# A selective-state mixer in blocks of 256 tokens: work of neighbouring blocks interleaved, norms applied in PSUM, rows redistributed by TensorE

### What does this kernel compute?

```python
x = x + mixer(layernorm(x)); x = x + ffn(layernorm(x))          # x: 2048 tokens x 128
# mixer: 32 heads, 8 values and 32 states per head
value = silu(conv(W_in x));  gate = W_in x;  dt, kd per head and token
bc = (W_bc @ value).reshape(T, H, 4, N)                         # Bz, Bx, Cz, Cx
bc = bc / (sqrt(sum(bc * bc, axis=-1)) + 1e-8)
def step(z, s):                                                 # one token
    S = 1 / (1 + dt*k + dt*dt*A)
    z = S * (z - dt*A*s + dt*Bz*u)
    s = s + dt*z + dt*Bx*u
    y = Cz @ z + Cx @ s
out = W_out @ ((y + skip*value) * silu(gate))
```

### Which lines change?

The program of each engine is laid out anew. The products of a block's first half run at the end of the block before, behind that block's first scores, and the products of its second half run in the recursion, behind the second scores and the local outputs of the preceding block. W_bc is not held but streamed through a ring of four tiles. The norms' scales are spread by a 32-bit product from one 32-partition quadrant, and applied in PSUM. The pieces for `ub` and `kin` change partitions through products with the identity. The running products are made in place, within the block before. The second scores of the preceding block are masked ahead of step ten of the recursion.

```diff
 # TensorE
+            def scale(b, k):                      # pick is 0/1, f32
+                rows = slice(32 * q, 32 * q + 32)
                 for g4 in range(4):
-                    mm = pe.matmul(slot(SLOT[k])[:, TB * g4:TB * g4 + TB], sel3[:, rows:rows + P],
-                                   rt3[:, 2 * gh + q // 2, :], start=True, stop=True)
+                    mm = pe.matmul(slot(k % 2)[:, TB * g4:TB * g4 + TB], pick[rows, P * g4:P * g4 + P], rt[rows, gh, :],
+                                   start=True, stop=True)
...
+            def own_values(b):
+                pe.wait_ge(vt_ready, b + 1)
+                for gh in range(2):
+                    for r in range(4):
+                        for j in range(4):
+                            g4 = (j + r) % 4
+                            col = CH * DH * (4 * gh + g4)
+                            mm = pe.matmul(ps[32 * j:32 * j + 32, 2, col:col + CH * DH],
+                                           ident[:, 32 * g4:32 * g4 + 32], VT[:, gh, :, DH * j:DH * j + DH],
+                                           start=True, stop=True)
...
+                pe.wait_ge(kraw_ready, 2 * b + gh + 1)          # in chunk_inputs
+                by_group = ps[:, 6, :].rearrange("p (a g d) -> p a g d", g=4, d=DH)
+                for r in range(4):
+                    for j in range(4):
+                        g4 = (j + r) % 4
+                        mm = pe.matmul(by_group[32 * j:32 * j + 32, :, g4, :], ident[:, 32 * g4:32 * g4 + 32],
+                                       kraw[:, :, DH * j:DH * j + DH], start=True, stop=True)
...
+            def first_half(b, before):
+                dt_rows(b)
+                if before:
+                    chunk_inputs(b - 1, 1)
+                    scores(b - 1, 1)
+                    outputs_local(b - 1)              # waits for both masks of b - 1
...
+                dt_inner(b)
+                products(b, 1)                        # 8 units, with sums of squares
+                own_values(b)
+                scale(b, 0)
+                scale(b, 1)
+                if before:
+                    outputs_state(b - 1, {4: lambda: scale(b, 2), 7: lambda: scale(b, 3)})
...
+            def second_half(b, before, after):
+                gate(b)
+                if before:
+                    projection(b - 1)
+                if after:
+                    value(b + 1)
+                    d_rows(b + 1)                     # its second part waits for x1_ready, b
+                scale(b, 4)
+                chunk_inputs(b, 0)
+                scale(b, 5)
+                scores(b, 0, {4: lambda: scale(b, 6)})
+                scale(b, 7)
+                if after:
+                    pe.wait_ge(gm_ready, 2 * b + 1)
+                    products(b + 1, 0)
 # ScalarE
+            def next_block(b):
+                products_turned(b)
+                rows_out(b, 0, 0, 4)
+                inverse_products(b)
+                rows_out(b, 0, 4, 8)
+                roots(b, 0)
 # VectorE
+            def operands(b, gh, after_e=lambda: None, after_t=lambda: None, after_scale=lambda: None):
+                step(slot(0), raw[:, 0, gh], slot(0))
+                step(A, A, steps(pd, gh, 0))
+                step(over_time(E[:, 1, gh]), A, steps(S[:, 0], gh, 0))
+                step(over_time(E[:, 0, gh]), A, steps(S[:, 1], gh, 0))
+                after_e()
+                step(slot(1), raw[:, 1, gh], slot(1))
+                step(over_time(T0), B, steps(Z[:, 0], gh, 1))
+                step(over_time(T1), B, steps(Z[:, 1], gh, 1))
+                after_t()
+                step(slot(0), raw[:, 3, gh], slot(0))
+                step(over_time(raw[:, 3, gh]), A, steps(S[:, 0], gh, 1))
+                step(slot(1), raw[:, 2, gh], slot(1))
+                step(over_time(raw[:, 2, gh]), A, steps(S[:, 1], gh, 1))
+                after_scale()
+                step(B, B, steps(pi, gh, 1))
+                step(over_time(C[:, 0, gh]), B, steps(Z[:, 0], gh, 1))
+                step(over_time(C[:, 1, gh]), B, steps(Z[:, 1], gh, 1))
...
-            own = {12: turn_values, 15: lambda b: row_scales(b, 0)}
-            last = {1: lambda b: input_moves(b - 1), 3: lambda b: mask_scores(b - 1, 1), 9: lambda b: gated(b - 1)}
...
-            with dve.Fori(1, NB) as b:
-                coefficients(b, lambda b: mask_scores(b - 1, 0))
-                recursion(b, {**own, **last})
-                operands(b, lambda b: (residual(b - 1), skipped(b)))
+            def block_steps(b, before, after):
+                def between_blocks():
+                    if before:
+                        gated(b - 1)                  # waits for outputs_state(b - 1)
+                def scores_in():
+                    mask_scores(b, 0)
+                hooks = {2: lambda b: row_scales(b, 0), 13: turn_values}
+                if before:
+                    hooks[9] = lambda b: mask_scores(b - 1, 1)
+                coefficients(b)
+                recursion(b, hooks)
...
+                operands(b, 0, after_t=between_blocks, after_scale=lambda: turn_b(b, 0))
+                if before:
+                    residual(b - 1)
+                skipped(b)
+                row_scales(b, 1)
+                operands(b, 1, after_e=(lambda: running_products(b + 1)) if after else (lambda: None), after_t=scores_in)
+                turn_b(b, 1)
 # GpSimd
+                pool.tensor_tensor(C[:, 0, gh], C[:, 0, gh], raw[:, 3, gh], ALU.add).then_inc(ec_pool, 1)
+                pool.tensor_tensor(C[:, 1, gh], C[:, 1, gh], raw[:, 2, gh], ALU.add).then_inc(ec_pool, 1)
 # tiles
-        w_bc = sb("w_bc", [P, 2, NQ * NH * NS])
+        w_ring = sb("w_ring", [P, 4, 2 * 4 * P])
```

More of the change, by code:

```diff
@@ L140, in mixer_kernel @@
         C_rows = C[:, :, :, :].rearrange("p k h (g l c) -> p k (h g) c l", l=L, c=CH)
-        sq = C[:, :, 1]
+        T0, T1 = (AB[:, 0].rearrange("p l a -> p (l a)")[:, HU * i:HU * i + HU] for i in range(2))
         VD = E[:, 1, 1, 0:HU // 2]
@@ L197, in mixer_kernel @@
         x4_ready = sem("x4_ready")
-        coef_mm = sem("coef_mm")
+        x4b_ready = sem("x4b_ready")
+        w_slot = [sem(f"w_slot{i}") for i in range(4)]
+        d_mm = sem("d_mm")
+        dt_mm = sem("dt_mm")
+        gate_mm = sem("gate_mm")
+        ub_mm = sem("ub_mm")
+        kin_mm = sem("kin_mm")
+        local_mm = sem("local_mm")
         d_out = sem("d_out")
@@ L259, in mixer_kernel @@
         REC = 2 * 2 * M
-        EH = 9
+        EH = 14
         EC = 2 * EH
[L262 to L269, removed]
+        EP = 8
+        OPERAND = (0, 1, 3, 2)
+        FREE = (None, None, 4, 7, 11, 14, EH + 4, EH + 7)
         PRO_XN = 2 * TT + 2 + 1
@@ L308, in _, with weights @@
             xtiles = a["x"].rearrange("(b i p) d -> b p i d", i=2, p=P)
+            def weights(b, gh):
+                for q in range(4):
+                    k = 4 * gh + q
+                    if not isinstance(b, int) or 16 * b + 2 * k > 6:
+                        sp.wait_ge(w_mm, 16 * b + 2 * k - 6)
+                    sp.dma_start(w_ring[:, q, :], a["w_bc"][k]).then_inc(w_slot[q], 16)
+            weights(0, 0)
             x4_blocks, x4b_blocks = (a[n].rearrange("p (b t) -> b p t", t=TB) for n in ("x4", "x4b"))
@@ L323, in residual_rows, with steps_of @@
             def residual_rows(b):
-                sp.wait_ge(x_loaded, 16)
                 sp.wait_ge(x1_ready, b + 1)
                 sp.dma_start(xt[:, :, :], xtiles[b]).then_inc(xt_loaded, 16)
-            residual_rows(0)
[L329 to L333, removed]
+            def steps_of(b):
+                sp.wait_ge(d_mm, 2 * b)
+                sp.dma_start(x4[:, :], x4_blocks[b]).then_inc(x4_ready, 16)
+                sp.wait_ge(x4_stored, 64)
+                sp.wait_ge(dtv_mm, b)
+                sp.dma_start(x4b[:, :], x4b_blocks[b]).then_inc(x4b_ready, 16)
+            sp.wait_ge(x4_stored, 64)
+            weights(0, 1)
+            steps_of(1)
+            weights(1, 0)
+            residual_rows(0)
+            with sp.Fori(1, NB - 1) as b:
+                weights(b, 1)
+                steps_of(b + 1)
+                weights(b + 1, 0)
                 residual_rows(b)
-            sp.wait_ge(w_mm, 8 * NB)
+            weights(NB - 1, 1)
+            residual_rows(NB - 1)
+            sp.wait_ge(w_mm, 16 * NB)
             sp.dma_start(w1, a["w1"]).then_inc(ffn_w, 16)
@@ L392, in scale @@
[L392 to L403, removed]
+                    mm.then_inc(dt_mm, 1)
@@ new lines, in dt_inner, with products, sums @@
+            def dt_inner(b):
+                pe.wait_ge(coef_used, 10 * b + 10)
+                for half in range(2):
+                    mm = pe.matmul(ps[:, 3, TB * half:TB * half + TB], sel_in[:, P * half:P * half + P], x4b[:, :],
+                                   start=True, stop=True)
+                mm.then_inc(dtv_mm, 1)
+            def products(b, gh):
+                def sums(u):
```

(215 more changed lines are left out.)

408 lines of the change are left out of this document (174 added, 234 removed).

### Where does the old version spend its time?

How to read it: one execution, slowest core, us unless ns; L and a number is a source line. 1 busy time by engine, 2 the same in 40 slices (tenths; PEclk the granted TensorE clock), 3 DMA queues, 4 the chain that set the end, 5 groups by cost and what they waited for, 6 DMA issues and landing times.

```text
span 1206.5 us, 37203 instructions
## 1 busy us (share of the span) xinstructions
PE 794.7 (66%) x15792; PEld 617.3 (51%) x15792; DVE 941.4 (78%) x1879; ACT 537.9 (45%) x1005; POOL 444.1 (37%) x517
## 2 busy tenths in 40 slices
PE   2429553896359773895459783796449773695488
PEld 2326443665357553664347562564347563563366
DVE  5668797959796797949797697958887697958851
ACT  2246334563525434554535534454435534364043
POOL 2000651335250560426350570516441560516540
PEclk9769775996569875797659875897659975797579
DMA  6100000000000000000000000000000000000001
GB/s 228 58 1 1 7 2 3 3 0 14 2 4 1 12 4 3 2 1 14 2 4 1 1 15 2 3 1 14 2 4 2 1 13 3 3 1 25 3 4 36
DMA packets 10179, 15.05 MB, mean 12 GB/s; under 512 B 2080, under 2 KB 8368, under 8 KB 9616
## 3 DMA queue, kind: packets, MB, share of 16 engines
q1 hardware_dynamic: 10000, 12.45, 3.2%
HBM read 9.77 MB, written 2.49 MB: 10 GB/s over the span
## 4 chain that ended last, share of the span: by engine, by line
PE 34%; DVE 30%; issue 17%; ACT 9%; POOL 8%; DMA 1%; DVEq 0%; POOLq 0%; SPq 0%; ACTq 0%
PE ps L420 18%; PE ps L433 9%; DVE C L1000 5%; DVE pi L911 3%; DVE raw L1000 3%; ACT pd L659 3%; DVE raw L993 3%; ACT pi L663 3%; DVE E L1024 2%; POOL st_all L834 2%; DVE raw L901 2%; ACT vb L748 2%; POOL st_all L829 2%; POOL raw L809 2%; DVE pi L927 2%
## 5 line engine op out<-in xcount | busy, mean ns | idle before, releaser
L420 PE MATMUL ps<-V,w_bc 128*128 128x256 f32 x1024 | 235.2, 384 | 23.5 <-DVE AB L931 23.5
L479 PE MATMUL ps<-C,raw 32*32 32x32 f32 x8192 | 139.1, 235 | 130.1 <-issue 68.5
L420 PEld LDWEIGHTS ps<-V,w_bc 128*128 128x128 f32 x1024 | 191.1, 191 | 59.1 <-issue 34.1
L479 PEld LDWEIGHTS ps<-C,raw 32*32 32x32 f32 x8192 | 128.9, 138 | 145.3 <-issue 144.8
L803 POOL TENSOR_TENSOR E<-raw,ZS 128x1024 f32<-128x1024 f32 x16 | 54.2, 3385 | 366.6 <-DVE raw L1000 366.6
L953 DVE TENSOR_TENSOR rec_t<-AB,ZS 128x128 f32<-128x128 f32 x512 | 149.5, 331 | 0.7
L957 DVE TENSOR_TENSOR ZS<-ZS,rec_t 128x128 f32<-128x128 f32 x512 | 147.5, 327 | 0.6
L748 ACT ACTIVATE vb<-raw 32x128 f32<-32x128 f32 x256 | 78.6, 307 | 150.1 <-POOL raw L837 96.2
L693 ACT ACTIVATE C<-ps 128x1024 f32<-128x1024 f32 x64 | 65.5, 1024 | 148.2 <-PE ps L420 148.0
L993 DVE TENSOR_TENSOR raw<-raw,ps 128x1024 f32<-128x1024 f32 x64 | 76.4, 1214 | 69.8 <-PE ps L406 69.7
L497 PE MATMUL ps<-ub,E 128*32 128x32 f32 x2048 | 33.9, 242 | 136.7 <-DVE raw L1052 68.7
(11 more groups left out here) (158 smaller groups left out, 1670.2 us busy)
## 6 DMA issues: line engine op xcount, KB each, us to landing
w_bc<-in_w_bc SPq DMA_DIRECT2D x2, 2048.0 KB, 10.6
x_scratch<-raw SPq DMA_DIRECT2D x1, 1024.0 KB, 3.9
xt<-in_x SPq DMA_DIRECT2D x8, 128.0 KB, 4.0
out_y<-C SPq DMA_DIRECT2D x4, 256.0 KB, 2.3
x<-x_scratch SPq DMA_DIRECT2D x7, 128.0 KB, 2.9
coef<-in_sel SPq DMA_DIRECT2D x1, 512.0 KB, 5.1
w_conv<-in_conv_w SPq DMA_DIRECT2D x1, 512.0 KB, 4.5
w_bc<-in_w SPq DMA_DIRECT2D x2, 256.0 KB, 2.7
```

The lines of the kernel that those rows point to most:

```text
L420: mm = pe.matmul(slot(k % 2)[:, TB * g4:TB * g4 + TB], w_bc[:, half, col:col + P], V[:, half, :], start=(half == 0), stop=(half == 1))
L479: mm = pe.matmul(ps[rows, 4 + bank, L * m:L * m + L], EF[comp][rows, gc, :], C_rows[rows, comp, gc // CH, gc % CH, :], start=(comp == 0), ...
```

### How long did it take before?

| What | Value |
|---|---|
| median of 3 runs | 1210.91 us (1210.85 to 1211.7) |
| the profiled execution, time and span | 1208.41 us, 1206.5 us |
| TensorE matmul busy, VectorE busy | 794.7 us (66%), 941.4 us (78%) |
| ScalarE busy, GpSimd busy | 537.9 us (45%), 444.1 us (37%) |
| mean granted TensorE clock | 0.772 of full |
| VectorE L957, the second instruction of the recursion | x512, 147.5 us, mean 327 ns |
| VectorE L993, scaling with the norms | x64, mean 1214 ns, 69.8 us idle before, for TensorE L406 |
| VectorE L920, coefficient alpha | 24.4 us idle before, for ScalarE L659 |
| ScalarE L663, the inverse running products | 3.76 us, behind a table load of 1.28 us |
| TensorE L497, one half's chunk inputs | x128 in 4.6 us, 455.8 to 460.4 us |
| ScalarE L748, spreading one chunk's state | x4 in 1.28 us |

### Faster or slower?

Run time went up by 14.8%.

The kernel with the change takes 1391.52 us (median; 1387.77 to 1394.17) against 1211.31 us before on the same chip: 1.148 times the time, 95% interval 1.145 to 1.151. The profiled execution took 1392.39 us with a span of 1390.4 us.

The account below looks back on a forecast made before the run. TensorE's estimated 129 us of work a block nearly fills the old period, so its waits count; the cycle sums to 157 us, 20 above now, over seven passes less overlap about +110 on 1211: forecast 1320 us, range 1225 to 1385.

Parts of the forecast that it names:

- A block's new cycle sums to 157 us, 20 above now: Whole block: its stretches in order, from the mask to the second scores' mask, sum to 157 us, 20 above now.
- The stretch of VectorE's first operand half: VectorE's first operand half, with the wait for the state outputs, down to the second row scales: 30 us.
- from the last product to the coefficients: Step rows, between the next block's first products (27 us) and the coefficients (10 us): 1 us.
- the stretch with the second half's products: Mask, local outputs, half the products (22.2 us), turned values and first scale: 33 us.
- the recursion up to the mask: VectorE reaches the mask hook after nine double steps of 2.6 or 2.3 us, plus row scales: 25 us.
- the first scores with their mask: First scores with a scale inside, and mask: 18 us of the block's cycle.
- Over seven passes less some overlap, about +110 us: Whole kernel: the cycle's 20 us excess over seven block passes, less some overlap, adds about 110 us.
- Eight scales cost 14.7 us a block for 5.8: TensorE's 32-bit scales: 64 instructions of 0.23 us a block, 14.7 us for 5.8 now.
- The identity products add 10 us: TensorE's products with the identity add an estimated 10 us to its work in a block.
- 129 us of TensorE work: TensorE's estimated work in a block, 129 us, nearly fills the old period, so every wait of TensorE counts.
- VectorE needs 25 us to the mask hook, the scores are ready after 15, so 10 us of TensorE waits: Second scores ready near 15 us into the recursion, mask hook reached after 25; TensorE waits about 10 us.
- The way to the other side: Overlapping small products, cheaper scales: VectorE's 104 us of work sets a period near 130; kernel 1155 us; faster: chance 0.15.

### Why the direction was right and the size too small

The main cause: the new layout hangs the pass over a block on TensorE, which got more to do and meets its own results late. The two largest costs are the step rows `dt_rows`, for which VectorE's coefficients wait, placed behind the next block's first products in TensorE's order (placed inside those products, with nothing else altered, the kernel took 1304.9 instead of 1391.5 us) and the 32-bit scales (with one product each, rounded to bf16, it took 1313.2 us). With both altered so and the skip product moved forward it took 1206.2 us, level with the kernel before, 1210.5 us. The 119 us of work that VectorE lost show up as waiting: 64.8 us of a pass instead of 25.8.

- "A block's new cycle sums to 157 us, 20 above now." The sum came out nearly right, 161.8 us for the block in the middle against 137.3 before, but by luck: its terms were off both ways. The stretch of VectorE's first operand half took 36.2 us for 30, and from the last product to the coefficients it took 7.9 us where the step rows were put at 1, most of it the 7.0 us that TensorE stood still at the head of its loop. Against that, the stretch with the second half's products took 29.5 us for 33, the recursion up to the mask 22.2 for 25, and the first scores with their mask 15.7 for 18. The seven passes from the first block's coefficients to the eighth's took 1082.0 us against 941.0, 141 us more, which is the 20 us by seven.
- "Over seven passes less some overlap, about +110 us." This is the step that failed. Seven times 20 us is 140; the 20 us were already a difference of whole passes, and no row stood behind taking 30 us off for overlap. And the two ends of the program were put at nothing: counted at VectorE's second coefficient instruction, the product of the running products and their inverses, the first block is 26.4 us later (101.3 instead of 74.9 us), since `dt_rows` stands behind the first products there too, and from the last block's to the end it takes 16.4 us longer (207.0 instead of 190.6). The sum 141.0 + 26.4 + 16.4 us is the difference of the two spans, 183.9 us, up to rounding. The discount and the ends are the whole miss of 71.5 us. The sum carried through would have given about 1350 us for the passes alone; the measured 1391.5 us lies 6.5 us above the upper bound of 1385. The 26.4 us fell to 17.6 with `dt_rows` inside the products, and the 16.4 us to 1.1 with the mask at step six and bf16 scales together: the ends carry, at least in part, the same costs as the passes.
- "Eight scales cost 14.7 us a block for 5.8." Too small: 23.7 us in the profiled pass. The price of 0.23 us an instruction held where the products stood just ahead (1.99 us for 8), but the scales between the state outputs take 3.77 us for the same 8, behind short instructions and waits; the granted clock is 0.50 while they run, the 1.2 GHz level.
- "The identity products add 10 us." Too large: 3.0 + 1.7 = 4.7 us a pass. "129 us of TensorE work": 117.8 us busy, to which 14 us come in which TensorE stood still and the profile shows nothing that it waited for.
- "VectorE needs 25 us to the mask hook, the scores are ready after 15, so 10 us of TensorE waits." VectorE started the recursion at 554.8 us and reached the mask after 22.2 us, and the scores were ready after 9.4; TensorE waited 14.0 us. Masking at step six instead took 35 us off (1356.1 us). But the same wait fell to 1.3 us with the mask at step ten, once `dt_rows` ran earlier. The step number is not a cost of its own; it is late only when the recursion starts as late as the scores do.
- Missed: TensorE's 9.6 us ahead of `d_rows`. A single buffer of values ties it to VectorE's skip product. With that product moved forward the wait was 1.5 us, and the kernel 17 us faster (1374.8 us).
- The way to the other side, VectorE with 104 us of work setting a pass of 130 us: VectorE did 97.0 us of work and waited for the other 64.8 us of the pass, and the scales came dearer and not cheaper.

What stays open: why the mask at step six and the bf16 scales together give 125 us where the single ones give 113, and how the last 6 us between their pass (143.6 us) and that of the kernel before divide. What ends TensorE's stop at the head of its loop, and how much of the 87 us came from getting `dt_rows` ahead of it, is open too; no run isolates any of these. And the scales that cost TensorE little were rounded to bf16: the kernel before spread unrounded ones as bf16 products in three parts, 46.7 us for the whole kernel, and no run put that way into the new layout.

### What carries over to other kernels?

When work moves from a busy engine to another that is nearly as busy, add up the other's whole pass first, its waits with it. Here TensorE's +23.6 us of work in a pass came with a pass longer by 24.5 us, but the work alone does not set the pass: with `dt_rows` earlier TensorE did 118.1 us of work in a pass, not less, and the pass took 147.7 us instead of 161.1. In an in-order engine, put the small instruction that starts the longest chain on the other engines ahead of bulk work that nobody is waiting for; that was worth 87 us here, the stop at the head of the loop included. A sum that comes out right can hold terms that are wrong both ways, so check it term by term. And carry a per-pass difference through as it is, ends of the program included, with no discount that no row supports.

### What did the runs show of the hardware?

- A weight tile of 32 rows is no cheaper than one of 128. Eight instructions of a scale (32 x 128 weights) and eight of the products (128 x 128 weights) both take 1.99 us at a granted clock of 1.00, with weight loads of 185 and 190 ns. The Trainium skill, "TensorE: Matmul & The Clock Gate", section "LDWEIGHTS (loading the stationary operand)", says that a 32 x 128 weight load takes the same time as a 128 x 128 one, since the columns count; the trace agrees.
- Taking a wait away can come with a lower clock behind it. With the skip product moved forward, a wait of 9.6 us became one of 1.5 us and one of 4.45 us later on, and the 24 us from 634 us on ran at a granted clock of 0.50, the 1.2 GHz level, instead of 0.68. That cost 4.0 us more for the same instructions.
- VectorE's recursion is slower while GpSimd works. Timelines of the kernel after, VectorE around the last instructions of the states on GpSimd, which end at 570.2 us:

```profile
568.58 0.71 DVE L1005 TENSOR_TENSOR ZS<-ZS,rec_t 128x128 f32<-128x128 f32 x2
569.22 0.83 DVE L1001 TENSOR_TENSOR rec_t<-AB,ZS 128x128 f32<-128x128 f32 x2
...
570.50 0.48 DVE L1001 TENSOR_TENSOR rec_t<-AB,ZS 128x128 f32<-128x128 f32 x2
570.91 0.48 DVE L1005 TENSOR_TENSOR ZS<-ZS,rec_t 128x128 f32<-128x128 f32 x2
...
569.54 0.69 POOL L893 TENSOR_TENSOR carry<-st_all 128x64 f32<-128x64 f32 x2
```

  In this recursion two of these instructions take 0.60 to 0.97 us while GpSimd works and about 0.48 us from then on. Over the whole kernel one takes 278 ns on average where no GpSimd instruction overlaps it and 418 ns where one overlaps it for more than half of its time. A double step is four such pairs, about 1.6 us with GpSimd silent instead of the 2.3 us that the busy time of the kernel before gives on average. The two instructions of the skip product took 3.64 us while two of GpSimd's additions ran, and 0.70 us with the skip product moved forward, where GpSimd was silent (3.6 to 4.0 us in all eight blocks of the one, 0.70 to 0.73 in all of the other). The Trainium skill, "SBUF — State Buffer", section "SBUF: two separate sides", says that a VectorE operation with two SBUF inputs and a GpSimd operation that reads SBUF exclude each other on a shared pair of ports for a whole instruction; the longer pairs fit that, though no run here took GpSimd's work away.
